# Reordering the opening of a fused graph-gather and 30-step FFN kernel: later GpSimd sums, a cast on ScalarE, paced zero products

## Chip, cores, metric

The kernel runs on all 8 cores of one Trainium2 chip, the same program on each, with 8 of the 64 graphs per core. The metric is the device time of the slowest core in microseconds (us). No core talks to another.

## What is computed

For 64 graphs of 128 nodes with 128 channels, `x` is f32 and `adj` holds integers, of which 1 to 4 name a relation. With `ln` a layer norm without weights over the channels, and `ffn_ln` one with weights:

```python
masks = (adj[None] == [1, 2, 3, 4])              # one 0/1 matrix for each relation
h = einsum('rbnm,bmd->rbnd', masks, ln(x))       # gather
x = x + einsum('rbnd,rdo->bno', h, weight) + gnn_bias
h = ln(x)
for _ in range(30):
    h = h + 0.01 * tanh(h)
    h = h * sigmoid(h)
    h = einsum('bsc,dc->bsd', ffn_ln(h), W) + b
out = x + h
```

## The kernel before, in words

Everything stays in on-chip memory; each core loads its 8 graphs once and stores them once. Graphs come in four duos `j` of two, and the duos in two waves `w` of two. Each engine has one program, written out by hand in order, and waits on semaphores; nothing is planned at run time.

**Loads.** SP's queue starts `x_in` for duo 0, duo 1, then duos 2 and 3 together, then `gw_sb`, `rows` and `fw_sb` (lines 248 to 254). ScalarE's queue starts `adj_in` in the same three pieces (lines 321 to 323). `adj_loaded[1]` is the landing of duo 1's piece, `adj_loaded[2]` that of the second wave's.

**Opening, by engine.** VectorE takes the statistics of x (L398), finds 1/sqrt(variance) for a wave with three operations (`root_step`: L416, L423, and a scan at L427), makes four masks (L466, one per relation and wave), the shift (`mean_r`, L445), the high f16 parts of the normed x (`high`, L453) and the low parts (`low`, L460), which are what is left over from ScalarE's f32 normed x. Its order is: statistics of duos 0 and 1; three times a root step and a mask; shift, high(0), fourth mask, high(1), low(0), low(1); then the same for wave 1. After it come `add_gnn` (L496: x1 = y + xg, from PSUM), the statistics and roots of x1, and `first_h` (L506), the normed x1 that enters the steps.

ScalarE casts the first wave's adjacency to f16 (L330), makes the normed x (`normed`, L338), copies the gathered sums out of PSUM (`copy_h`, L344), and in the steps does tanh (L363), silu (L368), a copy (L372) and two of the eight results (L380).

GpSimd clears and fills constants, then casts the second wave's adjacency (L283) when it lands, then makes `xg` = x + bias for duos 0 and 1 (`with_bias`, L286), two products with `fw` (L294, L295), and `xg` of duos 2 and 3, all as soon as `x`, `rows` and `fw_sb` have landed. Once `b_raw` is there it makes `x1b` for four duos (L302), which the last of the 30 steps alone reads. In the steps it adds a bias to two results (`add_bias`, L309).

TensorE multiplies zeros (`warm_up`, L611), which nothing reads: `WARM_AT_START` products when the zeros are there, `WARM_AFTER_LOAD` more when `adj_loaded[1]` is through. Then it gathers: `gather(g, c)` (L593) multiplies the high (c = 0) or low (c = 1) part of graph g with its four masks; a bank is summed after the low part, and `copy_h(g)` waits for that. `weigh(g)` (L605) multiplies the four gathered matrices, once copied, with the four weights. Gather of graphs 0 to 3, weigh 0 to 2, then gather of 4 to 7 among the other weighs, two transposes for the weights of the steps, weigh 6 and 7, and 10 zero products more before the steps.

One f32 product of 128 by 128 stands in the trace as two matmul records.

Of the kernel before, what the change touches and what calls it, by code (L numbers as in the profile page):

```python
# [34 lines left out]
R = 4  # L35
# [4 lines left out]
DUOS = GRAPHS // DUO  # L40
WAVES = 2
PER_WAVE = DUOS // WAVES
WAVE = DUO * PER_WAVE
BANK = 512
PARTS = 2
# [40 lines left out]
def root_ops(n):  # L86

    return ROOT_OPS * (n + 1)

WARM_AT_START = 11
WARM_AFTER_LOAD = 11
WARM_BEFORE_STEPS = 10


# [10 lines left out]
def build(nc, x, adj_t, gw, vectors, fw, out):  # L107
    ctx = ExitStack()
    with ctx:
        def sb(name, shape, dt=FP32):  # L110
            return ctx.enter_context(nc.sbuf_tensor(name, shape, dt))

        def sem(name):
            return ctx.enter_context(nc.semaphore(name))

        def sems(name, n):
            return [sem(f"{name}{i}") for i in range(n)]
# [20 lines left out]
        adj_in = sb("adj_in", [P, DUOS, DUO, P], I32)  # L138
        adj_b = sb("adj_b", [P, DUOS, DUO, P], F16)
# [24 lines left out]
        def blocks(t):  # L164

            return t.rearrange("p (g k) -> p g k", k=BLOCK)
# [30 lines left out]
        adj_loaded = sems("adj_loaded", 3)  # L197
# [6 lines left out]
        adj_cast = sems("adj_cast", 3)  # L204
# [3 lines left out]
        hi_ready = sems("hi_ready", DUOS)  # L208
        lo_ready = sems("lo_ready", DUOS)
        mask_ready = sems("mask_ready", WAVES)  # L210
# [9 lines left out]
        b_raw_ready = sem("b_raw_ready")  # L220
# [10 lines left out]
        silu_ready = sems("silu_ready", DUOS)  # L231
# [6 lines left out]
        def load(engine, tile, source, duos, loaded):  # L238
            a, b = duos
            piece = source[:, a * DUO:b * DUO, :].rearrange("p (j g) c -> p j g c", g=DUO)  # L240
            engine.dma_start(tile[:, a:b], piece).then_inc(loaded, 16)
# [24 lines left out]
        @block.gpsimd  # L266
        def _(pool):
            nc.gpsimd.memset(ident[:], 0.0).then_inc(zeroed, 1)
            nc.gpsimd.memset(factors[:], 0.0).then_inc(zeroed, 1)
            nc.gpsimd.memset(coefs[:], 0.0).then_inc(zeroed, 1)  # L270
            pool.wait_ge(zeroed, 3)
            nc.gpsimd.affine_select(out=ident[:], in_=ident[:], compare_op=ALU.not_equal, fill=1.0, base=0,
                                    pattern=[[-1, P]], channel_multiplier=1).then_inc(ident_ready, 1)

            for w in range(WAVES):
                nc.gpsimd.memset(blocks(factors[:, w])[:, :, ONE_AT], 1.0)
            for i, factor in enumerate(ROOT_FACTORS):
                for k, c in enumerate(IN_POWERS):
                    last = nc.gpsimd.memset(blocks(coefs[:, i])[:, :, 3 * k], c * factor * math.sqrt(P))
            last.then_inc(scan_ready, 1)  # L280

            pool.wait_ge(adj_loaded[2], 16)
            nc.gpsimd.tensor_copy(adj_b[:, PER_WAVE:], adj_in[:, PER_WAVE:]).then_inc(adj_cast[2], 1)  # L283

            def with_bias(j):
                nc.gpsimd.tensor_tensor(xg[:, j], x_in[:, j], gb_row.unsqueeze(1).to_broadcast([P, DUO, P]),  # L286
                                        ALU.add).then_inc(xg_ready[j], 1)

            pool.wait_ge(weights_loaded, 16 * N_WEIGHT_DMAS)
            for loaded in x_loaded:  # L290
                pool.wait_ge(loaded, 16)
            for j in range(PER_WAVE):
                with_bias(j)
            nc.gpsimd.tensor_tensor(fw_w[:], fw_sb[:], lnw_row, ALU.mult).then_inc(fw_scaled, 1)  # L294
            nc.gpsimd.tensor_tensor(fw_b[:], fw_sb[:], lnb_row, ALU.mult).then_inc(fw_scaled, 1)  # L295
            for j in range(PER_WAVE, DUOS):
                with_bias(j)

            pool.wait_ge(b_raw_ready, 1)
            for j in range(DUOS):  # L300
                pool.wait_ge(x1_ready[j], 1)
                nc.gpsimd.tensor_tensor(x1b[:, j], x1[:, j], b_raw[:].unsqueeze(1).to_broadcast([P, DUO, P]),  # L302
                                        ALU.add).then_inc(x1b_ready[j], 1)

            def add_bias(i, g):
                j, e = divmod(g, DUO)
                final = i == STEPS - 1
                pool.wait_ge(scaled[g], i + 1)
                nc.gpsimd.tensor_tensor((o_sb if final else H)[:, j, e], V[:, j, e],  # L309
                                        x1b[:, j, e] if final else b_row[:], ALU.add).then_inc(biased[g], 1)  # L310

            pool.wait_ge(b_row_ready, 1)
            for i in range(STEPS):
                for g in BY_ACT:
                    add_bias(i, g)


        @block.scalar
        def _(act):

            load(act, adj_in, adj_t, (0, 1), adj_loaded[0])
            load(act, adj_in, adj_t, (1, 2), adj_loaded[1])
            load(act, adj_in, adj_t, (2, 4), adj_loaded[2])
            act.wait_ge(ident_ready, 1)
            nc.scalar.activation(warm[:], ident[:, 0:1], ACT.Silu)


            for j in range(PER_WAVE):
                act.wait_ge(adj_loaded[j], 16)
                nc.scalar.copy(adj_b[:, j], adj_in[:, j]).then_inc(adj_cast[j], 1)  # L330

            def normed(j):

                w = j // PER_WAVE
                act.wait_ge(shift_ready[w], 1)
                for e in range(DUO):
                    k = (j * DUO + e) % WAVE
                    last = nc.scalar.activation(xn[:, j, e], x_in[:, j, e], ACT.Identity, bias=mean_r[:, w, k:k + 1],  # L338
                                                scale=root_of(j * DUO + e))
                last.then_inc(xn_ready[j], 1)  # L340

            def copy_h(g):
                act.wait_ge(h_summed, g + 1)
                nc.scalar.activation(h_sb[:, g].rearrange("p r n -> p (r n)"), h_ps[g % H_BANKS], ACT.Copy,  # L344
                                     scale=1.0 / XSCALE).then_inc(h_copied, 1)

            normed(0)
            normed(1)
            for g in range(H_BANKS):
                copy_h(g)  # L350
            normed(2)
            normed(3)
            for g in range(H_BANKS, GRAPHS):
                copy_h(g)
            act.wait_ge(w_turned, 1)
            nc.scalar.copy(w_eff[:], wt_ps).then_inc(w_eff_ready, 1)

            def tanh(i, j):
                act.wait_ge(h_ready[j], i + 1)
                for g in BY_ACT:  # L360
                    if g // DUO == j and i > 0:
                        act.wait_ge(biased[g], i)
                nc.scalar.activation(T[:, j], H[:, j], ACT.Tanh, scale=1.0 / HSCALE).then_inc(tanh_ready[j], 1)  # L363

            def silu(i, j):
                act.wait_ge(sum_ready[j], i + 1)
                source = u_ps[j] if j in SUM_BY_PE else U[:, j]
                nc.scalar.activation(G[:, j], source, ACT.Silu, scale=1.0 / HSCALE).then_inc(silu_ready[j], 1)  # L368

            def copy_gt(i, j):  # L370
                act.wait_ge(turned[j], i + 1)
                nc.scalar.copy(g_t[:, j], gt_ps[j]).then_inc(gt_ready[j], 1)  # L372

            def scaled_result(i, g):

                j, e = divmod(g, DUO)
                w = j // PER_WAVE
                act.wait_ge(product_ready[g], i + 1)
                act.wait_ge(root_op[w], root_ops(FIRST_STEP + i))  # L379
                nc.scalar.activation(V[:, j, e], result_ps(g), ACT.Copy, scale=root_of(g)).then_inc(scaled[g], 1)  # L380

            for i in range(STEPS):
                for stage in (tanh, silu, copy_gt):
                    for j in range(DUOS):
                        stage(i, j)
                for g in BY_ACT:
                    scaled_result(i, g)
# [196 lines left out]
        def _(pe):  # L584
# [24 lines left out]
            def warm_up(n):  # L609
                for _ in range(n):  # L610
                    nc.tensor.matmul(warm_ps, zeros[:], zeros[:], start=True, stop=True)  # L611

            pe.wait_ge(zeros_ready, 1)
            warm_up(WARM_AT_START)

            pe.wait_ge(adj_loaded[1], 16)
            warm_up(WARM_AFTER_LOAD)


            for j in (0, 1):  # L620
                for c in range(PARTS):
                    for e in range(DUO):
                        gather(j * DUO + e, c)
            for g in (0, 1, 2):
# [87 lines left out]
```

## Time and profile before

| | us |
|---|---|
| median of 3 runs | 170.99 (170.40 to 171.27) |
| profiled execution, its own time | 170.89 |
| its span on the slowest core (core 2) | 169.0 |
| spans of the other seven cores | 167.2 to 168.1 |
| busy on core 2: TensorE / VectorE / ScalarE / GpSimd | 162.7 / 153.6 / 140.1 / 36.7 |

The profile is of one execution. Times in it count from the first instruction of a core. The span is the time between a core's first and last instruction; 1.9 us of the device time lie outside the slowest core's span. An engine's idle time in brackets ahead of an instruction is followed by what ended it. Durations of matmuls are modelled at their ends, so consecutive matmuls overlap in the listing.

### The profile page before, as it was taken

The numbers are of one execution on the slowest core, as the hardware profiler recorded it, in microseconds if no ns is written. First come the engines' busy times: TensorE is split into PE (matmuls) and PEld (weight loads), VectorE is DVE, ScalarE is ACT, GpSimd is POOL, SyncE is SP. The second block draws the span as 40 slices with busy tenths as digits, with TensorE's granted clock in tenths as the row PEclk, the third lists the DMA queues.
The fourth block names the chain that finished last, engine by engine and source line by source line (L and its number), as shares of the span: only waits on it lengthen the run. The fifth ranks groups of instructions, "written<-read, shape, count | busy, mean of one in ns | idle before, by whom it ended". The sixth has DMA issues, their size and how long they took to land.

```text
span 169.0 us, 3780 instructions; the slowest of 8 cores (167.2 to 169.0 us)
## 1 busy us (share of the span) xinstructions
PE 162.7 (96%) x1106; PEld 142.5 (84%) x1106; DVE 153.6 (91%) x601; ACT 140.1 (83%) x441; POOL 36.7 (22%) x101
## 2 busy tenths in 40 slices
PE   7599999999999999999999999999999999999992
PEld 7489898878888888888888888888888888988882
DVE  1299979999999999999999999999999999999993
ACT  4148518999999999999999999999999999999991
POOL 4073061112222221112222222111122222221112
PEclk9969999999999999999999999999999999999998
DMA  3900000000000000000000000000000000000003
GB/s 102 273 14 0 6 0 0 2 6 0 0 2 4 0 0 0 2 6 0 0 0 4 2 2 0 4 0 0 0 6 0 2 0 0 4 2 0 0 4 124
DMA packets 1604, 2.40 MB, mean 14 GB/s; under 512 B 176, under 2 KB 816, under 8 KB 1584
## 3 DMA queue, kind: packets, MB, share of 16 engines
q1 hardware_dynamic: 1152, 1.64, 3.0%
q10 hardware_dynamic: 432, 0.52, 1.2%
q8 instruction: 9, 0.15, 0.4%
q14 instruction: 11, 0.09, 0.2%
HBM read 1.64 MB, written 0.52 MB: 13 GB/s over the span
## 4 chain that ended last, share of the span: by engine, by line
DVE 44%; ACT 29%; issue 11%; PE 9%; DMA 4%; ACTq 1%; DVEq 0%
DVE st L398 26%; ACT T L363 19%; DVE root L427 9%; ACT V L380 5%; ACT G L368 5%; PE ps L605 4%; DVE factors L416 4%; DMA adj_in<-in_adj 4%; DVE factors L423 3%; PE ps L611 3%; PE ps L593 2%; DVE H L557 2%; DVE H L506 1%; DVE o_sb L557 1%; ACTq L379 0%
## 5 line engine op out<-in xcount | busy, mean ns | idle before, releaser
L667 PE MATMUL ps<-w_eff,g_t 128*128 128x128 f32 x480 | 64.4, 287 | 0.0
L667 PEld LDWEIGHTS ps<-w_eff,g_t 128*128 128x128 f32 x480 | 59.0, 190 | 1.9
L557 DVE SCALAR_TENSOR_TENSOR H<-ps,root,b_row 128x128 f32<-128x128 f32 x174 | 50.3, 345 | 0.8
L309 POOL TENSOR_TENSOR H<-V,b_row 128x128 f32<-128x128 f32 x58 | 26.4, 455 | 111.1 <-ACT V L380 111.0
L398 DVE BATCH_NORM_STATS2 st<-G 128x6 f32<-128x256 f32 x120 | 45.2, 424 | 4.2 <-ACT G L368 0.2
L363 ACT ACTIVATE T<-H 128x256 f32<-128x256 f32 x120 | 43.2, 407 | 4.1 <-DVE H L506 3.5
L656 PE MATMUL ps<-T,ident 128*128 128x256 f32 x120 | 37.6, 395 | 0.0
L652 PE MATMUL ps<-H,ident 128*128 128x256 f32 x120 | 35.9, 381 | 0.1
L372 ACT COPY g_t<-ps 128x256 f32<-128x256 f32 x120 | 35.9, 396 | 0.0
L661 PE MATMUL ps<-ident,G 128*128 128x128 f32 x240 | 32.2, 277 | 0.0
L661 PEld LDWEIGHTS ps<-ident,G 128*128 128x128 f32 x240 | 27.6, 140 | 4.7
L380 ACT ACTIVATE V<-ps,root 128x128 f32<-128x128 f32 x60 | 22.0, 367 | 10.3 <-DVE root L427 8.8
L656 PEld LDWEIGHTS ps<-T,ident 128*128 128x128 f32 x120 | 20.2, 189 | 7.6 <-ACT T L363 6.2
L541 DVE TENSOR_TENSOR U<-H,T 128x256 f32<-128x256 f32 x60 | 22.6, 417 | 0.1
L368 ACT ACTIVATE G<-ps 128x256 f32<-128x256 f32 x60 | 22.4, 374 | 0.0
L652 PEld LDWEIGHTS ps<-H,ident 128*128 128x128 f32 x120 | 18.5, 190 | 4.0 <-DVE H L506 0.5
L368 ACT ACTIVATE G<-U 128x256 f32<-128x256 f32 x60 | 21.3, 404 | 0.0
L427 DVE TENSOR_TENSOR_SCAN root<-factors,coefs 128x64 f32<-128x64 f32 x64 | 18.3, 286 | 0.0
L611 PE MATMUL ps<-zeros 128*128 128x128 f32 x64 | 11.0, 348 | 3.1 <-DMA adj_in<-in_adj 2.1
L611 PEld LDWEIGHTS ps<-zeros 128*128 128x128 f32 x64 | 10.6, 260 | 3.4 <-DMA adj_in<-in_adj 2.3
L416 DVE TENSOR_SCALAR factors<-st 128x16 f32<-128x16 f32 x64 | 11.3, 177 | 0.2
L423 DVE TENSOR_SCALAR factors<-factors 128x40 int32<-128x40 int32 x64 | 11.1, 173 | 0.0
(46 smaller groups left out, 61.2 us busy)
## 6 DMA issues: line engine op xcount, KB each, us to landing
out<-o_sb SPq DMA_DIRECT2D x2, 256.0 KB, 2.1
adj_in<-in_adj ACTq DMA_DIRECT2D x2, 128.0 KB, 4.7
x_in<-in_x SPq DMA_DIRECT2D x2, 128.0 KB, 4.5
x_in<-in_x SPq DMA_DIRECT2D x1, 256.0 KB, 6.7
adj_in<-in_adj ACTq DMA_DIRECT2D x1, 256.0 KB, 6.9
gw_sb<-in_L_gnn_weight SPq DMA_DIRECT2D x1, 256.0 KB, 7.1
rows<-in_vectors SPq DMA_DIRECT2D x1, 256.0 KB, 6.0
fw_sb<-in_L_ffn_W SPq DMA_DIRECT2D x1, 64.0 KB, 7.0
```

The lines of the kernel that those rows point to most:

```text
L363: nc.scalar.activation(T[:, j], H[:, j], ACT.Tanh, scale=1.0 / HSCALE).then_inc(tanh_ready[j], 1)
L368: nc.scalar.activation(G[:, j], source, ACT.Silu, scale=1.0 / HSCALE).then_inc(silu_ready[j], 1)
L372: nc.scalar.copy(g_t[:, j], gt_ps[j]).then_inc(gt_ready[j], 1)
L380: nc.scalar.activation(V[:, j, e], result_ps(g), ACT.Copy, scale=root_of(g)).then_inc(scaled[g], 1)
L398: nc.vector.bn_stats(st[:, j], src[:, j].rearrange("p g c -> p c g")).then_inc(stats_ready[j // PER_WAVE], 1)
L427: nc.vector.tensor_tensor_scan(root[:, w], factors[:, w], coefs[:, factor_of(n)], 0.0, ALU.mult, ALU.add).then_inc(root_op[w], 1)
L557: done = stt(out=(o_sb if final else H)[:, j, e], in0=result_ps(g), scalar=root_of(g), in1=x1b[:, j, e] if final else b_row[:], op0=ALU.mu ...
L611: nc.tensor.matmul(warm_ps, zeros[:], zeros[:], start=True, stop=True)
L652: nc.tensor.matmul(u_ps[j], ident[:], H[:, j], start=True, stop=False)
L656: nc.tensor.matmul(u_ps[j], ident[:], T[:, j], start=False, stop=True).then_inc(sum_ready[j], 1)
L661: last = nc.tensor.transpose(gt_ps[j][:, e], G[:, j, e], ident[:])
L667: nc.tensor.matmul(result_ps(g), g_t[:, j, e], w_eff[:], start=True, stop=True).then_inc(product_ready[g], 1)
```

## The change

On GpSimd, the cast of the second wave's adjacency goes, the first two `xg` sums wait for `lo_ready[1]` (VectorE's low part of duo 1), the two `fw` products and the other two sums wait for `hi_ready[3]` (high part of duo 3), and the four `x1b` sums move from ahead of the steps into steps 0 to 3, one in each, behind that step's first silu. ScalarE does that cast behind `normed(1)` and ahead of its first `copy_h`. TensorE has 17 zero products at its start for 11, 3 behind the load for 11, and 1, 1 and 3 behind the first three masks; and it gathers all four high parts of wave 0 ahead of its four low parts.

```diff
--- before.py
+++ after.py
@@ -89,8 +89,9 @@
 
 
 
-WARM_AT_START = 11
-WARM_AFTER_LOAD = 11
+WARM_AT_START = 17
+WARM_AFTER_LOAD = 3
+WARM_PER_MASK = (1, 1, 3)
 WARM_BEFORE_STEPS = 10
 
 
@@ -279,9 +280,6 @@
                     last = nc.gpsimd.memset(blocks(coefs[:, i])[:, :, 3 * k], c * factor * math.sqrt(P))
             last.then_inc(scan_ready, 1)
 
-            pool.wait_ge(adj_loaded[2], 16)
-            nc.gpsimd.tensor_copy(adj_b[:, PER_WAVE:], adj_in[:, PER_WAVE:]).then_inc(adj_cast[2], 1)
-
             def with_bias(j):
                 nc.gpsimd.tensor_tensor(xg[:, j], x_in[:, j], gb_row.unsqueeze(1).to_broadcast([P, DUO, P]),
                                         ALU.add).then_inc(xg_ready[j], 1)
@@ -289,16 +287,18 @@
             pool.wait_ge(weights_loaded, 16 * N_WEIGHT_DMAS)
             for loaded in x_loaded:
                 pool.wait_ge(loaded, 16)
+            pool.wait_ge(lo_ready[1], 1)
             for j in range(PER_WAVE):
                 with_bias(j)
+            pool.wait_ge(hi_ready[3], 1)
             nc.gpsimd.tensor_tensor(fw_w[:], fw_sb[:], lnw_row, ALU.mult).then_inc(fw_scaled, 1)
             nc.gpsimd.tensor_tensor(fw_b[:], fw_sb[:], lnb_row, ALU.mult).then_inc(fw_scaled, 1)
             for j in range(PER_WAVE, DUOS):
                 with_bias(j)
 
-            pool.wait_ge(b_raw_ready, 1)
-            for j in range(DUOS):
+            def with_b_raw(j):
                 pool.wait_ge(x1_ready[j], 1)
+                pool.wait_ge(silu_ready[0], j + 1)
                 nc.gpsimd.tensor_tensor(x1b[:, j], x1[:, j], b_raw[:].unsqueeze(1).to_broadcast([P, DUO, P]),
                                         ALU.add).then_inc(x1b_ready[j], 1)
 
@@ -309,8 +309,11 @@
                 nc.gpsimd.tensor_tensor((o_sb if final else H)[:, j, e], V[:, j, e],
                                         x1b[:, j, e] if final else b_row[:], ALU.add).then_inc(biased[g], 1)
 
+            pool.wait_ge(b_raw_ready, 1)
             pool.wait_ge(b_row_ready, 1)
             for i in range(STEPS):
+                if i < DUOS:
+                    with_b_raw(i)
                 for g in BY_ACT:
                     add_bias(i, g)
 
@@ -346,6 +349,8 @@
 
             normed(0)
             normed(1)
+            act.wait_ge(adj_loaded[2], 16)
+            nc.scalar.copy(adj_b[:, PER_WAVE:], adj_in[:, PER_WAVE:]).then_inc(adj_cast[2], 1)
             for g in range(H_BANKS):
                 copy_h(g)
             normed(2)
@@ -615,10 +620,13 @@
 
             pe.wait_ge(adj_loaded[1], 16)
             warm_up(WARM_AFTER_LOAD)
-
-
-            for j in (0, 1):
-                for c in range(PARTS):
+            for r in range(R - 1):
+                pe.wait_ge(mask_ready[0], r + 1)
+                warm_up(WARM_PER_MASK[r])
+
+
+            for c in range(PARTS):
+                for j in (0, 1):
                     for e in range(DUO):
                         gather(j * DUO + e, c)
             for g in (0, 1, 2):
```

## Rows read from the trace of the kernel before

**Rows 1.** All cores: span and mean granted TensorE clock.

```profile
core 2: 169.0 us, clock 0.987
...
core 4: 168.1 us, clock 1.000
```

**Rows 2.** Timeline of ScalarE, first tanh of duos 2 and 3: core 2, then core 0.

```profile
25.21 0.93 ACT L363 ACTIVATE T<-H 128x256 f32<-128x256 f32 x2 [3.53 <-DVE H L506]
...
24.23 0.93 ACT L363 ACTIVATE T<-H 128x256 f32<-128x256 f32 x2 [3.67 <-DVE H L506]
```

**Rows 3.** Chain that ended last, core 2, opening: start us, us, what.

```profile
1.17 6.17 DMA adj_in<-in_adj
...
20.76 1.80 PE ps L605 x16
...
23.58 0.43 DVE factors L416
```

**Rows 4.** Timeline of TensorE, core 2: start us, us, instruction, [idle before <-releaser].

```profile
7.39 4.35 PE L611 MATMUL ps<-zeros 128*128 128x128 f32 x22 [2.07 <-DMA adj_in<-in_adj]
...
13.30 2.84 PE L605 MATMUL ps<-gw_sb,h_sb 128*128 128x128 f32 x24
```

**Rows 5.** Core 2's engines from 8 to 9 us; the last 1.00 or 0.50 is PEclk.

```profile
8.00:9.00 1.00, 1.00 (x7) 1.00 (x7) 1.00 (x6) 0.00 (x0) 0.36 (x1) 0.50 0.33 114
```

**Rows 6.** Timeline of TensorE, core 4.

```profile
6.37 2.72 PE L611 MATMUL ps<-zeros 128*128 128x128 f32 x22 [0.86 <-DMA adj_in<-in_adj]
```

**Rows 7.** Timeline of VectorE, core 2.

```profile
8.76 0.57 DVE L445 SCALAR_TENSOR_TENSOR mean_r<-st,root 128x4 f32<-128x4 f32 x1
...
10.89 1.55 DVE L460 TENSOR_TENSOR part<-xn,part 128x256 f16<-128x256 f32 x2
12.37 0.75 DVE L398 BATCH_NORM_STATS2 st<-x_in 128x6 f32<-128x256 f32 x2
...
13.59 0.70 DVE L423 TENSOR_SCALAR factors<-factors 128x40 int32<-128x40 int32 x1
...
14.99 0.15 DVE L445 SCALAR_TENSOR_TENSOR mean_r<-st,root 128x4 f32<-128x4 f32 x1
15.07 1.11 DVE L453 TENSOR_SCALAR part<-x_in,st,root 128x128 f16<-128x128 f32 x4
16.16 0.43 DVE L460 TENSOR_TENSOR part<-xn,part 128x256 f16<-128x256 f32 x1
...
22.65 0.42 DVE L496 TENSOR_TENSOR x<-ps,xg 128x256 f32<-128x256 f32 x1 [0.65 <-PE ps L605]
...
24.03 0.18 DVE L423 TENSOR_SCALAR factors<-factors 128x40 int32<-128x40 int32 x1
```

**Rows 8.** Timeline of GpSimd, core 2.

```profile
8.64 0.67 POOL L283 CAST adj_b<-adj_in 128x512 f16<-128x512 int32 x1 [6.08 <-DMA adj_in<-in_adj]
10.11 1.45 POOL L286 TENSOR_TENSOR xg<-x_in,rows 128x256 f32<-128x256 f32 x2 [0.81 <-DMA fw_sb<-in_L_ffn_W]
...
21.17 2.79 POOL L302 TENSOR_TENSOR x1b<-x,b_raw 128x256 f32<-128x256 f32 x4 [6.92 <-DVE b_raw L527]
28.96 1.03 POOL L309 TENSOR_TENSOR H<-V,b_row 128x128 f32<-128x128 f32 x2 [5.01 <-ACT V L380]
```

**Rows 9.** Timeline of ScalarE, core 2.

```profile
7.37 0.41 ACT L330 CAST adj_b<-adj_in 128x256 f16<-128x256 int32 x1 [2.97 <-DMA adj_in<-in_adj]
9.36 1.65 ACT L338 ACTIVATE xn<-x_in,mean_r,root 128x128 f32<-128x128 f32 x4 [1.59 <-DVE mean_r L445]
12.42 2.06 ACT L344 ACTIVATE h_sb<-ps 128x512 f32<-128x512 f32 x4 [1.41 <-PE ps L593]
```

**Rows 10.** Core 0: timeline of GpSimd, then of TensorE.

```profile
10.41 0.61 POOL L283 CAST adj_b<-adj_in 128x512 f16<-128x512 int32 x1 [7.84 <-DMA adj_in<-in_adj]
...
10.98 2.92 PE L605 MATMUL ps<-gw_sb,h_sb 128*128 128x128 f32 x24 [0.95 <-DMA gw_sb<-in_L_gnn_weight]
```

**Rows 11.** Timeline of VectorE, core 2, step 0.

```profile
26.44 1.10 DVE L398 BATCH_NORM_STATS2 st<-G 128x6 f32<-128x256 f32 x3
```

## The prediction, made before the change was run

> **What bounds the kernel now.** I read the cores first. Core 2 is the slowest, 169.0 us, and alone has a mean granted clock of 0.987; core 4 has 1.000 [rows 1]. Then ScalarE's timeline on each core: what follows the first tanh of duos 2 and 3, called the mark here, takes the same on all cores. On core 2 the mark is at 25.21 [rows 2], so 143.8 us follow it. The change touches the steps only with four sums on GpSimd, so I forecast the mark and add the rest.
>
> Next the chain of waits for core 2's opening. It waits for the second piece of adjacency until 7.34, then names TensorE alone up to 22.56, then VectorE's path to the mark [rows 3]. TensorE is so late there because it idled 2.07 us before that piece landed [rows 4]; then its granted clock stood at 0.50, 1.2 of 2.4 GHz [rows 5], and eleven zero products (22 records) took 4.35 us. Core 4 idled 0.86 us at the same place, kept its clock, and its eleven took 2.72 [rows 6]: 0.25 a product, against 0.40.
>
> VectorE's timeline shows a second limit. Beside work of GpSimd the same instruction is longer: the shift 0.57 against 0.15 later, two low parts 1.55 against 0.43 for one, L423 0.70 against 0.18 [rows 7]; GpSimd then runs its cast from 8.64 and sums from 10.11 [rows 8]. The two x statistics beside sums take 0.75 together and show no wait [rows 7].
>
> **Part 1: paced products, cast and sums off VectorE's first wave.** On core 2 the first eleven products end at 7.39 - 2.07 = 5.32. Six more cost 1.5 (at 0.25) to 2.4 us (at 0.40) and end at 6.8 to 7.7: the idle is 0.6 at most. I take the clock as kept, since core 4 kept it through 0.86. Three products then end at 8.15; the third mask is out when the shift starts, 8.8, and the 1 + 1 + 3 behind the masks end at about 9.6. Bounds for these five: nothing, to 5 x 0.40 = 2.0 behind the third mask.
>
> VectorE: the cast leaves GpSimd, so the shift costs 0.15. Four high parts take 1.11, a pitch of 0.26; with the fourth mask among them (0.2) the low parts may start at 8.84 + 1.24 = 10.1. But they need the normed x: it now starts at 8.95 and takes 1.65 [rows 9], so its second half is there at 10.6 and low(1) runs from 10.65 to 11.07, not to 10.89 + 1.55 = 12.44. That is 1.37 us earlier.
>
> **Part 2: order of the gathers.** High parts at 9.65 and 10.15, low parts at 10.6 and 11.15. A summed bank needs the fifth product instead of the third; the first is complete at about 11.0.
>
> **Part 3: the cast on ScalarE.** Not shown in the trace at this width on this engine. From below 0.41, the cast of half the width [rows 9]; from above 0.67, the same cast on GpSimd [rows 8]. I take 0.60, that of one of the four copies of 512 elements, 2.06 with a pitch near 0.48 [rows 9]. It runs from 10.6 to 11.2, as its data landed by 8.6. Queued behind it are all copies and then `normed(2)`; TensorE waits for the first copy, 11.2 to 11.8, and weighs from 11.87, not from 13.30 [rows 4]: **1.43 us earlier**. With 0.41 the copy waits for the gather and 0.15 more is gained; with 0.67, 0.07 is lost.
>
> **Part 4: is TensorE unbroken from there?** Yes before, to 22.56. Its next need from VectorE is high(2), at 11.87 + 2.7 = 14.6. VectorE: statistics 11.05 to 11.8. The first two sums now start at 11.1 and run 1.45 [rows 8], to 12.55; the next root step sits behind the second and waits 0.7. From there to L423 0.47 (13.12 to 13.59, a wait included), to the first high part 1.48 less the 0.52 that L423 waited, and 0.6 for two: 14.6. So it just fits, with no slack. If the statistics waited too, it would be up to 0.75 later; the row says not.
>
> The second burst, two products and two sums, waits for high(3) near 15 and is over by about 17.9 (at most 2 x 1.45). Behind that wait stand only these four and the steps. `fw_scaled` and the x1 sums wait for them; what they delay on VectorE, up to half of 1.45, meets 0.65 of idle that VectorE had ahead of its last `add_gnn` [rows 7]. I take nothing, upper end 0.1 for one collision.
>
> **Part 5: x1b into the steps.** 2.79 us of sums from 21.17 [rows 8] leave VectorE's last stretch before the mark: L416 falls from 0.43 [rows 3] to about 0.2, **0.23 earlier**. In steps 0 to 3 each sum of 0.7 stands behind the first silu, where VectorE runs three statistics for 1.10 [rows 11], and ahead of `add_bias`, before which GpSimd idled 5.01 in step 0 [rows 8]. I take nothing. Bounds: below nothing excluded, since nothing waits for x1b before the last step; above 4 x 0.42 (the shift's wait) = 1.7. No DMA is added or moved on SP's, ScalarE's or GpSimd's queue. The waits on masks queue only zero products and gathers, which need the masks anyway.
>
> **Sum.** Core 2: 1.43 + 0.23 = 1.66; mark 23.55. Core 0, next, is tied to the late third piece of adjacency: cast on ScalarE from 10.4 (GpSimd's started at 10.41), to 11.0, first copy to 11.6, weighing from 11.65 where it was 10.98 for the weights' landing [rows 10]: 0.67 later. But it then runs unbroken as on core 2, whose mark came 25.21 - 13.30 - 0.23 = 11.68 behind its first weigh: 23.33, before 24.23. Core 2 still ends last. Profiled time 170.89 - 1.66 = 169.2; the median, 170.99, is 0.1 above it: **169.3 us**, own range 168.7 to 170.0 (a core pair a little luckier in landings; 0.5 to 0.7 of waits back).
>
> **The port rule.** Rows 7 show waits of 0.4 to 0.7, about the rest of the GpSimd operation then running. The Trainium skill, page SBUF — State Buffer, section "Who interferes with whom", says that whichever engine issues first holds the pair of ports for its whole instruction and the other stands still, and that an instruction of VectorE with one SBUF input outside the two-port modes takes no part. By that, the moved sums do not vanish as a cost; they block the masks and root steps of wave 1 wherever they issue first.
>
> **Rivals.**
> (a) *The same waits in a new place*, slower. Place: VectorE from L416 of wave 1 to `first_h`. Price: if statistics hide nothing, the first two sums cost 0.75 more; four operations of the second burst at 0.5 each (between 0.42 and 0.52) give 2.0; less 0.1 to 0.2 of slack: 2.6, so 169.3 + 2.6 = 171.9. It decides once more than 1.66 of waits reach the chain. For it: VectorE has no slack at high(2). Against: the low parts are queued ahead of the burst, `add_gnn` reads PSUM, and 0.65 of idle lies behind. Chance 0.07. Half of it, 0.8 to 1.7 of waits, gives 170.2 to 171.0: chance 0.14.
> (b) *The clock falls all the same*: a landing late enough that TensorE idles between 0.86 and 2.07. The products after 7.7 then cost 0.40, the gather starts near 10.75, the first weigh comes near 12.55, the mark at 24.2: 169.9 to 170.2. Core 0's idle before its first weigh, 0.95, grows, which speaks for it. Chance 0.10.
> (c) *ScalarE's cast becomes the bound*: core 0's mark moves one for one with the landing of the third piece; landing at 11.0 instead of 10.4 gives 24.0, so 169.7 to 170.3. Chance 0.12.
> (d) *It does nothing*: on a core whose weights land after low(1) the first wait is void, and if core 0's kind bounds with its high parts no earlier than before, time stays near 170.9. Against: TensorE idled there for VectorE, and x1b is gone. Chance 0.06.
> The forecast has 0.51.
>
> **Numbers.** A measurement here tells about 0.5%, 0.85 us: faster is under 170.14, slower over 171.85. Faster: the forecast 0.51 and most of (b) and (c): 0.68. Within: the rest of these, the half of (a), and (d): 0.25. Slower: 0.07. Range 168.7 to 170.7: it takes in (b), (c) and part of (a).
>
> **What would show it.** Right: zero products on the slowest core at 0.25, clock 1.00 from 8 to 11 us; low(1) done 0.4 behind the normed x; the cast on ScalarE near 0.6 right behind it; weighing unbroken until the last `add_gnn`; the mark near 23.5 on the slowest core, 143.8 behind it. Wrong: TensorE waiting for L453 or L460 after its first weigh; L416 or L423 over 0.4 in steps 0 to 3 beside x1b; a first copy held by the cast for more than 0.3 on the slowest core; a span less mark other than 143.8.

## The result, and the profile after

The changed kernel took 169.30 us (median of 4 runs, 169.05 to 169.42) against 170.93 for the kernel before: a ratio of 0.991, 95% interval 0.988 to 0.994. Run twice more beside other kernels it gave 169.42 (ratio 0.9909, 0.9890 to 0.9928) and 169.08 (0.9893, 0.9859 to 0.9926). The gain is about 1.6 us, near 1%.

The cores of the profiled execution, with spans and mean granted clock:

```profile
core 0: 166.4 us, clock 1.000
...
core 5: 167.2 us, clock 1.000
core 6: 167.4 us, clock 0.997
core 7: 167.2 us, clock 1.000
```

No core has the 0.987 of before [rows 1]. The slowest is core 6. Its cast of the second adjacency piece waits for the landing until 7.17, nearly as long as core 2's before (7.37 [rows 9]), so the two can be laid side by side. The chain that ended last on core 6, opening (start us, us, what):

```profile
1.05 8.59 PE ps L616 x50
9.64 1.96 PE ps L598 x8
11.60 2.87 PE ps L610 x24
...
19.09 1.80 PE ps L610 x16
...
20.98 0.44 DVE x L501
...
21.90 0.19 DVE factors L421
```

L616 are the zero products, L598 the gathers, L610 the weighs. Before, the chain began with a wait for a landing and ended with 0.43 at the root step [rows 3]; now it is TensorE from 1.05 to 20.89 without a break, and the root step takes 0.19. VectorE on core 6:

```profile
8.57 0.15 DVE L450 SCALAR_TENSOR_TENSOR mean_r<-st,root 128x4 f32<-128x4 f32 x1
...
10.51 0.43 DVE L465 TENSOR_TENSOR part<-xn,part 128x256 f16<-128x256 f32 x1 [0.22 <-ACT xn L341]
10.85 0.76 DVE L403 BATCH_NORM_STATS2 st<-x_in 128x6 f32<-128x256 f32 x2
11.64 0.24 DVE L421 TENSOR_SCALAR factors<-st 128x16 f32<-128x16 f32 x1
...
11.99 0.71 DVE L428 TENSOR_SCALAR factors<-factors 128x40 int32<-128x40 int32 x1
...
13.48 1.11 DVE L458 TENSOR_SCALAR part<-x_in,st,root 128x128 f16<-128x128 f32 x4
...
15.35 0.67 DVE L465 TENSOR_TENSOR part<-xn,part 128x256 f16<-128x256 f32 x1
...
20.98 0.42 DVE L501 TENSOR_TENSOR x<-ps,xg 128x256 f32<-128x256 f32 x1 [0.36 <-PE ps L610]
```

The first wave is free of waits: the shift takes 0.15, and low(1) waits only for ScalarE's normed x and ends at 10.94. Waits beside GpSimd remain: L428 still takes 0.71 (L423 took 0.70 before [rows 7], and 0.18 without GpSimd), and the last low part takes 0.67 instead of 0.43. But they do not reach TensorE; VectorE still idles 0.36 ahead of its last `add_gnn`, where it idled 0.65 [rows 7]. GpSimd on core 6:

```profile
11.12 1.54 POOL L284 TENSOR_TENSOR xg<-x_in,rows 128x256 f32<-128x256 f32 x2 [8.56 <-DVE part L465]
...
24.67 0.73 POOL L302 TENSOR_TENSOR x1b<-x,b_raw 128x256 f32<-128x256 f32 x1 [7.38 <-ACT G L373]
27.00 0.45 POOL L309 TENSOR_TENSOR H<-V,b_row 128x128 f32<-128x128 f32 x1 [1.59 <-ACT V L385]
```

And ScalarE:

```profile
10.32 0.60 ACT L353 CAST adj_b<-adj_in 128x512 f16<-128x512 int32 x1
10.87 2.06 ACT L347 ACTIVATE h_sb<-ps 128x512 f32<-128x512 f32 x4
...
23.30 0.93 ACT L368 ACTIVATE T<-H 128x256 f32<-128x256 f32 x2 [3.29 <-DVE H L511]
```

The mark, the first tanh of duos 2 and 3, stands at 23.30 against 25.21 [rows 2]. What follows it is 167.4 - 23.3 = 144.1, 0.3 more than before. The 0.3 lies behind the steps: the 29 steps from the mark take 136.35 on both cores. Nor is this rest the same on all cores, as the prediction read it: it lies between 143.8 and 144.2 in either profile. (Two kernels below, with medians of five of six runs, had a sixth run of 186 to 187 us in which the cores of one die were slowed down; it is left out.)

The other cores show where the gain lies. Before, seven of the eight cores had their first weigh at 10.31 to 11.18, and the mark came 12.58 to 13.38 behind it; core 2 weighed at 13.30, with the mark 11.91 behind. In the changed kernel the first weigh comes at 10.42 to 11.62, and the mark 11.78 behind it on all eight. So a gain ahead of the first weigh is core 2's alone; the others gained 0.8 to 1.6 us behind it.

On other cores a new limit shows, ahead of the first weigh. TensorE on core 7:

```profile
4.63 5.02 PE L616 MATMUL ps<-zeros 128*128 128x128 f32 x34
9.48 1.89 PE L598 MATMUL ps<-mask,part 128*128 128x512 f16 x8
```

And VectorE there:

```profile
5.71 0.60 DVE L458 TENSOR_SCALAR part<-x_in,st,root 128x128 f16<-128x128 f32 x2
6.22 0.29 DVE L471 TENSOR_SCALAR mask<-adj_b 128x512 f16<-128x512 f16 x1
```

Its first high parts were there at 6.31 and the fourth mask at 6.51, but the first gather started at 9.48, behind the zero products. The products reach the latest cores too. The latest mark of all, 23.40, is core 5's, and its ScalarE waited for the gathers ahead of its first copy:

```profile
10.97 2.07 ACT L347 ACTIVATE h_sb<-ps 128x512 f32<-128x512 f32 x4 [0.60 <-PE ps L598]
```

Its span is 0.2 below core 6's only by what follows the mark.

### The profile page after: what moved, and what is told of

It is laid out like the page before. It is cut to its first block, busy times and chain, and to the rows that moved or that the text cites. A ratio compares the mean times of both kernels' runs of the same rounds, so it can differ in the third digit from the quotient of the medians.

```text
span 167.4 us, 3795 instructions; the slowest of 8 cores (166.2 to 167.4 us)
## 1 busy us (share of the span) xinstructions
PE 162.9 (97%) x1112; PEld 142.4 (85%) x1112; DVE 151.9 (91%) x601; ACT 140.5 (84%) x442; POOL 36.1 (22%) x100
## 4 chain that ended last, share of the span: by engine, by line
DVE 45%; ACT 29%; PE 12%; issue 11%; ACTq 0%; DVEq 0%
DVE st L403 26%; ACT T L368 19%; DVE root L432 9%; ACT V L385 5%; PE ps L616 5%; ACT G L373 5%; PE ps L610 4%; DVE factors L421 4%; DVE factors L428 3%; PE ps L598 2%; DVE H L562 2%; DVE H L511 1%; DVE o_sb L562 1%; ACTq L384 0%; DVE x L501 0%
## 5 line engine op out<-in xcount | busy, mean ns | idle before, releaser
L616 PE MATMUL ps<-zeros 128*128 128x128 f32 x70 | 11.0, 327 | 1.1 <-DVE zeros L399 1.1
L616 PEld LDWEIGHTS ps<-zeros 128*128 128x128 f32 x70 | 10.6, 236 | 1.3 <-DVE zeros L399 1.1
L428 DVE TENSOR_SCALAR factors<-factors 128x40 int32<-128x40 int32 x64 | 11.1, 173 | 0.0
```

## The experiments

Two theories. The *path theory*, that of the prediction: GpSimd's work beside VectorE made TensorE wait, and the change takes these waits off the chain; the products matter only where a clock would fall. The *zero-product theory*: the gain is the clock that the products keep. Kernels grouped below ran on one chip with the kernel before; ratios are to that.

**The changed kernel again.**

> The changed kernel once more, as the mark beside which the next runs stand. Every theory: 169.0 to 169.6 us, ratio to the kernel before 0.988 to 0.994.

Measured: 169.42 us (0.9909, 0.9890 to 0.9928), 169.25 to 169.69. It is the mark for the next three.

**Old zero products, all else changed.**

```diff
-WARM_AT_START = 17
-WARM_AFTER_LOAD = 3
-WARM_PER_MASK = (1, 1, 3)
+WARM_AT_START = 11
+WARM_AFTER_LOAD = 11
```

The loop over the masks goes too.

> The changed kernel with the old zero products (11 at the start, 11 behind the load, none behind the masks). Path theory (the gain is that VectorE no longer holds up TensorE after its first weigh): nothing is lost on a core whose second adjacency piece lands before about 6.2 us, as 22 products end up to 0.7 us before 25 do; a core where TensorE idles about 2 us ahead of that piece falls to 1.2 GHz and its first weigh comes near 12.5: 168.8 to 170.2 us, by the landings of the run. Zero-product theory (the gain is the clock that the 17 products keep): 170.4 to 171.0 us, the gain gone, with a granted clock below 0.99 on the slowest core.

Measured: 169.48 us (0.9925, 0.9895 to 0.9956), 11 runs. Nine lie between 168.83 and 170.77 (this last, without a lowered clock, stays unexplained); in the two at 170.93 and 171.06 one core has a mean clock of 0.988 or 0.987. The profile is of the first of these. TensorE on its slowest core, 7:

```profile
7.31 4.35 PE L615 MATMUL ps<-zeros 128*128 128x128 f32 x22 [1.82 <-DMA adj_in<-in_adj]
11.48 1.91 PE L597 MATMUL ps<-mask,part 128*128 128x512 f16 x8
```

The same core's engines by stretches of 1 us (TensorE's clock is the third number from the right):

```profile
8.00:9.00 1.00, 1.00 (x8) 1.00 (x7) 1.00 (x7) 0.12 (x1) 0.00 (x0) 0.55 0.61 222
9.00:10.00 1.00, 1.00 (x7) 1.00 (x7) 1.00 (x6) 1.00 (x3) 0.00 (x0) 0.50 0.09 30
```

This is core 2 of before once more [rows 4, 5]: idle for 1.82, then half the clock, and a gather that starts at 11.48. The run costs 1.5 us over the median of those nine. But the median of this kernel is within 0.1 of the changed one's, so the theory that the gain is the clock falls; the two ratios, 0.9925 and 0.9909, leave room for some 0.3 us. What the new products do is keep such runs away: in the runs here, a core with a mean clock of 0.990 or less appears in 15 of 48 runs of the kernel before (median 171.55 with, 170.76 without) and in none of 54 undisturbed runs of the kernels that have the 25 products.

**Sums at once.** The changed kernel without GpSimd's two waits:

```diff
-            pool.wait_ge(lo_ready[1], 1)
             for j in range(PER_WAVE):
                 with_bias(j)
-            pool.wait_ge(hi_ready[3], 1)
             nc.gpsimd.tensor_tensor(fw_w[:], fw_sb[:], lnw_row, ALU.mult).then_inc(fw_scaled, 1)
```

> The changed kernel without GpSimd's two waits for VectorE's parts; the sums start when the weights have landed, with the cast still on ScalarE. Path theory: VectorE's high parts of wave 1 or the low parts of wave 0 wait for sums again, TensorE idles 0.4 to 1.1 us ahead of the gather of graph 4: 169.7 to 170.3 us. Zero-product theory: no loss, 169.0 to 169.6 us.

Measured: 170.23 us (0.9941, 0.9920 to 0.9962), 0.81 over the changed kernel. GpSimd on the slowest core, 7:

```profile
12.82 1.54 POOL L284 TENSOR_TENSOR xg<-x_in,rows 128x256 f32<-128x256 f32 x2
```

VectorE:

```profile
13.01 0.81 DVE L430 TENSOR_TENSOR_SCAN root<-factors,coefs 128x64 f32<-128x64 f32 x1
13.75 0.96 DVE L469 TENSOR_SCALAR mask<-adj_b 128x512 f16<-128x512 f16 x2
```

And TensorE:

```profile
11.81 2.84 PE L608 MATMUL ps<-gw_sb,h_sb 128*128 128x128 f32 x24
15.35 0.60 PE L596 MATMUL ps<-mask,part 128*128 128x512 f16 x2 [0.70 <-DVE part L456]
```

The sums of duos 2 and 3, which the change holds back behind `hi_ready[3]`, run beside wave 1's root step and masks here. The scan takes 0.81 and two masks 0.96, high(2) is late, and TensorE idles 0.70 ahead of the gather of graph 4, for which it does not wait in the changed kernel. That is most of the 0.81 measured. Seven of the eight cores idle there in this profile, by 0.60 to 1.35; in three profiles of the changed kernel none does.

**x1b ahead of the steps again**, all else changed:

```diff
             pool.wait_ge(b_raw_ready, 1)
+            for j in range(DUOS):
+                with_b_raw(j)
             pool.wait_ge(b_row_ready, 1)
             for i in range(STEPS):
-                if i < DUOS:
-                    with_b_raw(i)
```

The wait for the silu in `with_b_raw` goes too.

> The changed kernel with the four x1b sums ahead of the steps again. Path theory: VectorE's root step of x1 in wave 1 (0.18 us) waits 0.2 to 0.45 us for a sum and the rest follows it: 169.5 to 169.8 us. If the sums cost as much within the steps as ahead of them: 169.0 to 169.4 us.

Measured: 169.98 us (0.9937, 0.9913 to 0.9961), 0.56 over the changed kernel, more than was expected. GpSimd on the slowest core, 7:

```profile
19.32 2.80 POOL L301 TENSOR_TENSOR x1b<-x,b_raw 128x256 f32<-128x256 f32 x4 [2.86 <-DVE b_raw L531]
```

VectorE:

```profile
21.73 0.43 DVE L420 TENSOR_SCALAR factors<-st 128x16 f32<-128x16 f32 x1
22.19 0.18 DVE L427 TENSOR_SCALAR factors<-factors 128x40 int32<-128x40 int32 x1
```

On this core the sums end at 22.12 and hit L420 alone, for about 0.2 (it took 0.19 in the changed kernel's chain). VectorE on core 0:

```profile
21.08 0.69 DVE L420 TENSOR_SCALAR factors<-st 128x16 f32<-128x16 f32 x1
```

Here it is 0.5. What a core loses depends on where in a sum its root step begins. The profiled execution, 169.36, is the fastest of the six (up to 170.66), and its slowest core lost only 0.24 from first weigh to mark (12.02 against 11.78); that the slower runs had a larger loss on their slowest core is argued, not shown.

**The cast on GpSimd again**, on another chip (before 170.80):

```diff
+            pool.wait_ge(adj_loaded[2], 16)
+            nc.gpsimd.tensor_copy(adj_b[:, PER_WAVE:], adj_in[:, PER_WAVE:]).then_inc(adj_cast[2], 1)
...
             normed(1)
-            act.wait_ge(adj_loaded[2], 16)
-            nc.scalar.copy(adj_b[:, PER_WAVE:], adj_in[:, PER_WAVE:]).then_inc(adj_cast[2], 1)
```

> The changed kernel with the second wave's cast on GpSimd again. If the cast beside VectorE was a cost: on a core whose third adjacency piece lands near its shift and high parts, these wait 0.3 to 0.4 us and the gather, if it waits for them, starts later: 169.5 to 169.9 us. If the cast on ScalarE holds up the first copies and so costs as much as it gives: 168.9 to 169.4 us, with the first copy earlier on cores whose third piece lands after 9.5 us.

Measured: a ratio of 0.9907 (0.9886 to 0.9927), five runs from 169.15 to 169.62 (median 169.34). The wait does come back. GpSimd on core 0:

```profile
8.32 0.68 POOL L284 CAST adj_b<-adj_in 128x512 f16<-128x512 int32 x1 [5.76 <-DMA adj_in<-in_adj]
```

VectorE beside it:

```profile
8.44 0.90 DVE L459 TENSOR_SCALAR part<-x_in,st,root 128x128 f16<-128x128 f32 x2
```

Two high parts take 0.90 there, against 0.60 on core 7 above. But the ratio is that of the changed kernel within its interval: the low parts wait for the normed x anyway, so what the high parts lose does not arrive. Moving the cast brings nothing that can be measured, and costs nothing.

**The old order of the gathers**, same chip:

```diff
-            for c in range(PARTS):
-                for j in (0, 1):
+            for j in (0, 1):
+                for c in range(PARTS):
```

> The changed kernel with the old order of the first wave's gathers (high and low parts of duo 0, then of duo 1). Path theory: TensorE may wait for the low part of duo 0 before it may take duo 1's high parts, but the first copy is free 0.4 us earlier: first weigh within 0.2 us of before, 169.2 to 169.7 us. If the new order carries part of the gain: 169.7 us or more.

Measured: 0.9890 (0.9871 to 0.9909), five runs from 168.80 to 169.36, median 169.02, lower than either forecast. High parts first brings nothing either. Where nothing but the products holds TensorE, it rather costs: five cores of this profile have the mark 13.40 to 13.41 behind the first gather, against 13.71 or 13.72 on every core of the changed kernel's first profile. The ratios are too close to show whether this 0.3 reaches the time.

**The new zero products alone**, in the kernel before, same chip:

```diff
-WARM_AT_START = 11
-WARM_AFTER_LOAD = 11
+WARM_AT_START = 17
+WARM_AFTER_LOAD = 3
+WARM_PER_MASK = (1, 1, 3)
...
+            for r in range(R - 1):
+                pe.wait_ge(mask_ready[0], r + 1)
+                warm_up(WARM_PER_MASK[r])
```

> The kernel before with the new zero products alone. Path theory: falls of the clock go, VectorE's waits stay and TensorE still idles 0.4 to 1.1 us ahead of the gather of graph 4: 170.2 to 170.9 us. Zero-product theory: 169.2 to 169.8 us.

Measured: 170.38 us (0.9970, 0.9956 to 0.9984), 12 runs from 169.97 to 170.81, no core with a lowered clock. The gain is 0.4. TensorE on core 4, the gathers behind the first two:

```profile
10.87 1.47 PE L594 MATMUL ps<-mask,part 128*128 128x512 f16 x6 [0.90 <-DVE part L461]
```

TensorE keeps its clock and then waits 0.90 for VectorE's low part. Five other cores wait 0.18 to 1.57 ahead of the gather of graph 4: with the clock kept, the waits beside GpSimd are the bound.

**Fewer zero products**, in the changed kernel, same chip; it asks what the products cost where they hold the gather back:

```diff
-WARM_AFTER_LOAD = 3
-WARM_PER_MASK = (1, 1, 3)
+WARM_AFTER_LOAD = 0
+WARM_PER_MASK = (1, 1, 1)
```

> The changed kernel with 17 products at the start, none behind the load and 1, 1, 1 behind the masks. If the paced products themselves hold the first gather on the slowest core (the chain there is TensorE alone from the start), 5 fewer at 0.22 us start it up to 1.1 us earlier on a core whose parts are ready and change nothing where parts land late: 168.8 to 169.3 us. If they only keep the clock: 169.3 us or more, with a granted clock below 0.99 on a core.

Measured: 168.98 us (0.9896, 0.9865 to 0.9927), 168.42 to 170.23; no fall of the clock in six runs. On core 7 the first gather starts at 7.15, 2.3 earlier than in the changed kernel; then TensorE:

```profile
9.64 2.61 PE L610 MATMUL ps<-gw_sb,h_sb 128*128 128x128 f32 x21 [0.60 <-ACT h_sb L347]
```

An early core gains some 1.8 us at its first weigh. The latest mark of this execution (168.61 us) is at 22.54, where the changed kernel's was at 23.40. But the six runs spread over 1.8 us, where the changed kernel's spread over 0.2 to 0.4, and the ratio lies within the interval of the changed kernel's; no profile shows what made the longer runs long.

**The last four, on a third chip** (before 170.73). First the changed kernel, as the mark.

> The changed kernel once more, beside which the other three of this chip stand. Every theory: 169.0 to 169.6 us.

Measured: 169.08 us (0.9893, 0.9859 to 0.9926), 169.00 to 169.24. On this profile's core 0, among the slowest, the third piece of adjacency came late; ScalarE, then TensorE:

```profile
10.07 0.62 ACT L353 CAST adj_b<-adj_in 128x512 f16<-128x512 int32 x1 [2.33 <-DMA adj_in<-in_adj]
...
11.24 2.94 PE L610 MATMUL ps<-gw_sb,h_sb 128*128 128x128 f32 x24 [0.58 <-ACT h_sb L347]
```

The old gathers and the fewer products together, the two edits with the lowest ratios:

```diff
-WARM_AFTER_LOAD = 3
-WARM_PER_MASK = (1, 1, 3)
+WARM_AFTER_LOAD = 0
+WARM_PER_MASK = (1, 1, 1)
...
-            for c in range(PARTS):
-                for j in (0, 1):
+            for j in (0, 1):
+                for c in range(PARTS):
```

> The changed kernel with both edits that alone came out lower: the old order of the gathers, and 17 products at the start, none behind the load, 1, 1, 1 behind the masks. If TensorE's own work ahead of its first weigh is the bound (products, then gathers, then the first copy), both gains add on the slowest core: 168.3 to 168.8 us. If they free the same 0.4 us, the third piece of adjacency or late parts being next: 168.8 to 169.1 us. If either was luck of the landings: 169.2 to 169.6 us.

Measured: 169.18 us (0.9914, 0.9872 to 0.9956), 169.03 to 170.74; in the last of these a core has a clock of 0.990. Nothing is added up: no better than the changed kernel.

The same gathers, with no product behind the load at all:

```diff
-WARM_AFTER_LOAD = 3
-WARM_PER_MASK = (1, 1, 3)
+WARM_AFTER_LOAD = 0
+WARM_PER_MASK = (0, 0, 0)
```

> The same with 17 products at the start and none behind the load or the masks. If the 17 are enough to keep the clock: within 0.2 us of the kernel with 1, 1, 1, as these three cost 0.66 us only where the parts are ready by then. If the paced ones keep it: some runs 1 us and more above the rest, with a granted clock near 0.99 on the slowest core.

Measured: 169.79 us; the ratio without the longest run is 0.9915 (0.9861 to 0.9969). The six runs fall into two sets: 168.29, 168.86 and 169.03; and 170.55, 170.68 and 170.94, where a core's clock is 0.988 to 0.990. So the lowest time of the study and the falls come with the same edit; in these runs it is the products behind the load and the masks that keep the clock. With one behind each of the three masks (the kernel above and that of fewer zero products) it fell in one run of 12.

**The two waits of GpSimd alone**, in the kernel before:

```diff
+            pool.wait_ge(lo_ready[1], 1)
             for j in range(PER_WAVE):
                 with_bias(j)
+            pool.wait_ge(hi_ready[3], 1)
```

> The kernel before with the two waits of GpSimd's sums for VectorE's parts alone. Path theory: TensorE's idle ahead of the gather of graph 4 goes, 0.6 to 0.9 us of the gain: 170.0 to 170.5 us, with runs near 171 where the clock falls on a core. Zero-product theory: 170.6 to 171.2 us, as before.

Measured: 0.9919 (0.9879 to 0.9959), five runs from 168.88 to 169.91, median 169.61: 1.1 us by these two lines, or 1.0 against the runs of the kernel before without a fall, more than was expected. The sixth, 173.71, is left out; this kernel has the old products, and two of its cores have mean clocks of 0.988 and 0.980 there. TensorE on the profile's slowest core, 3:

```profile
11.72 2.84 PE L607 MATMUL ps<-gw_sb,h_sb 128*128 128x128 f32 x24
14.40 0.59 PE L595 MATMUL ps<-mask,part 128*128 128x512 f16 x2
```

VectorE, the root step ahead of the steps:

```profile
22.00 0.66 DVE L418 TENSOR_SCALAR factors<-st 128x16 f32<-128x16 f32 x1
```

The gather of graph 4 follows the weighs without a wait, as in the changed kernel (one core of eight waits there, 0.23); the collision with x1b is still there, 0.66 against 0.19 in the changed kernel.

## Why the prediction came out as it did

The forecast was 1.66 us; the first comparison gave 170.93 - 169.30 = 1.63. The sum is nearer than its terms, and that is in part luck: its 1.43 is core 2's gain ahead of the first weigh, while the other seven cores of the profile gained 0.8 to 1.6 behind theirs. That a core then runs unbroken was right: the mark was put 11.68 behind the first weigh, and 11.78 is what all eight cores have.

**TensorE's clock.** The 17 products close the idle time and the clock is kept, as forecast; rival (b) did not come. But the term of **1.43** was worked out on core 2 of one profile, where the clock had fallen, and such a core is in 15 runs of 48. On the cores that kept the clock the time was lost later, as on core 4 of the same profile; its TensorE:

```profile
14.74 0.61 PE L593 MATMUL ps<-mask,part 128*128 128x512 f16 x2 [0.71 <-DVE part L453]
```

The prediction took the clock from core 4 and not this wait. Its sum went by core 2, where TensorE was unbroken behind the first weigh, as the lowered clock had given VectorE time. Core 6 had no wait ahead of the gather of graph 4 either; the other six idled 0.42 to 1.07 there. Falls weigh little in a median: on each of the three chips, the median of the runs of before without a fall lies 0.06 to 0.19 below that of all its runs. The new products alone gave 0.4, which the falls do not explain, and undoing them moved the median by less than 0.1; this difference stays open. What carries the term is GpSimd's waiting: 0.81 by leaving it out, 1.0 to 1.1 alone. The prediction had the clock and these waits as one number.

**First wave.** Laid beside core 6, the steps hold: the 25 products end at 9.64 (forecast about 9.6), low(1) ends at 10.94 (forecast 11.07), the cast takes 0.60 (0.60), the first weigh comes at 11.52 (11.87), the rest is unbroken. The cast's move, however, was on the path only in name: undone, it moved nothing that can be measured. Nor did the order of the gathers give anything (Part 2). Rival (c) did not come on this core, since the cast's data had landed and the first copy starts at 10.87, as the cast ends.

**Second wave.** "Just fits, with no slack" was too tight: high(2) is there at 14.08 on core 6 (13.48 + 0.6 for its two graphs) instead of 14.6, and the gather of graph 4 follows the weighs at once. Statistics beside a sum took 0.76 for two, so the half of rival (a) did not come; on core 7, where the weights landed late, the first sums hit two masks (1.00) and the shift (0.69), and TensorE did not wait there either. The port rule of the Trainium skill (page SBUF — State Buffer, section "Who interferes with whom") has the second to issue stand still until the first is done; the trace agrees: L428 takes 0.71 and the last low part 0.67 beside the moved sums. The second of these waits was forecast to fall where there is slack, and it does: VectorE's idle time ahead of the last `add_gnn` went from 0.65 to 0.36.

**x1b.** Mis-sized: **0.23** forecast, 0.56 measured by undoing it. The 0.23 was read from core 2, where one instruction met the sums; the operation that took 0.41 there took 0.61 on core 4 of the same profile, and undone, the change lost 0.24 on core 7 and 0.5 on core 0. In the steps x1b costs nothing, as forecast: they take 136.35 before and after.

**Core 0's kind.** This step held on some cores and failed on others. Such a core was said to be tied to the third piece of adjacency through the cast on ScalarE. Core 0 of the third chip's profile is: cast from 10.07, first weigh at 11.24, where 11.65 was forecast from a cast at 10.4. But on other cores with early landings the 25 products held the first gather instead: core 7 had its high parts and masks by 6.51 and gathered from 9.48. The forecast priced the products for core 2 alone. This hold reaches cores that set the time (core 5 above), and fewer products brought the lowest runs of the study, 168.29 and 168.42, together with wider spreads. This suggests that the products buy even runs at the price of a floor: no run of the changed kernel is under 169.00.

**Behind the mark** 143.8 was forecast and 144.1 measured on core 6; the 0.3 lies in the last stores. A rest other than 143.8 was named as a sign of being wrong; the cores of before already spread by more than this.

The accounts: 0.81 + 0.56 = 1.37 for GpSimd's waits and x1b, and 0.06 to 0.19 for the falls that are gone, beside 1.63. What is left, 0.1 to 0.2, is within what these medians can tell apart. That the second part belongs to the falls is argued, not shown: undone alone, the products moved no median. No version here is clearly better than the changed kernel.

## What to carry to other kernels

A profile shows one execution and its unluckiest core: before a term is read from that core, see whether the other cores, which are only a little shorter, lose their time in the same place. Work of GpSimd that nobody needs soon costs most where it starts beside the other engine's critical operations; one wait that delays it to a stretch with slack can be worth more than moving it to another engine. Zero products that keep a clock pay in the runs where it would have fallen, and can hold up a core whose data come early in the others, so they are judged by many runs, not by one.

## What was unexpected in the hardware's behaviour

The same idle place of TensorE led to a lowered clock after 2.07 and 1.82 us, and not after 0.86, nor after 1.34 with the two waits alone, where core 4's eleven products took 2.72:

```profile
6.53 2.72 PE L613 MATMUL ps<-zeros 128*128 128x128 f32 x22 [1.34 <-DMA adj_in<-in_adj]
```

How long it is depends on when the adjacency lands, and a fall came in 15 of 48 executions of the same program. It cost 0.8 us before the change and 1.5 in the changed kernel with the old products.

The first zero products of a core took about 0.40 each although its listed clock was 1.00, and quickened sooner on some cores than on others: between 6 and 7 us the changed kernel's profile has 12 matmul records on core 6 and 7 on core 7. So the same 25 took 7.85 us on core 1 and 8.59 on core 7, though both had their first three masks by 6 us. No run here shows why.

Beside the same sums on GpSimd, two statistics took 0.75 to 0.76 together with no sign of a wait, while the scan went from 0.28 to 0.81; and beside GpSimd's cast an operation on only 128x4 went from 0.15 to 0.57 [rows 7, 8].
